# Mamba-2 layer on one core: both batches' hs turned by SBUF transfers and VectorE, scaled on GpSimd

## What was changed

The transposes of batch 1 on TensorE go; batch 1 takes the same way as batch 0, with `hs_pre`, `hs_rows`, semaphores and the square order of its own. The product with dt moves from VectorE to GpSimd for both batches. On TensorE the states move from behind two projections to behind three. The orders of VectorE (batch 1's convolution ahead of the first carry), ScalarE (states' copies and silus) and of the transfers change with it: stores first, then rows, hs, growth rows, weights, and the loads for the last stage at the end of the step.

```diff
-                    def spread(t):
+                    def spread(t, b):
-                        after(sp, "hs_ready", 2 * t)
+                        after(sp, "hs_ready", 2 * t + b)
                         if t:
-                            sp.wait_ge(hs0_turned, t)
+                            sp.wait_ge(hs_turned[b], t)
                         for j in range(SQS):
-                            sp.dma_start(hs_rows[bass.ts(j, SQ)], hs[:, t % 2, 0, bass.ts(j, NC * SQ)]).then_inc(hs_spread, 16)
+                            sp.dma_start(hs_rows[bass.ts(j, SQ), b], hs[:, t % 2, b, bass.ts(j, NC * SQ)]).then_inc(hs_spread[b], 16)
...
                     for n in range(1, TILES + 2):
-                        if n < TILES:
-                            for b in reversed(range(BATCH)):
-                                cs_for(n, b)
                         if n >= 2:
                             for b in range(BATCH):
                                 store(n - 2, b)
+                        if n < TILES:
+                            for b in range(BATCH):
+                                cs_for(n, b)
+                            for b in range(BATCH):
+                                spread(n, b)
+                            for b in range(BATCH):
+                                growth(n, b)
+                        if n + 2 <= TILES:
+                            load_pair(sp, G + n + 2)
                         if n - 2 == TILES - BODY + HALF:
                             ... (o_half, w_out)
                         if n - 2 == TILES - BODY + HALF + 1:
                             ... (g_first, gated_dram)
-                        if n < TILES:
-                            growth(n, 0)
-                            spread(n)
-                            growth(n, 1)
-                        if n + 2 <= TILES:
-                            load_pair(sp, G + n + 2)
...
@block.tensor
-                    def turn_hs(t, b):
-                        u = t * 2 + b
-                        after(pe, "hs_ready", u)
-                        after(pe, "prev_steps", u - 2)
-                        for c in range(NC):
-                            last = pe.transpose(turn_bank[b][:, c], hs[:, t % 2, b, bass.ts(c, CH)], ident[:])
-                        last.then_inc(hs1_turned, 1)
...
-                    turn_hs(0, 1)
                     for n in range(1, TILES + 1):
                         for b in range(BATCH):
                             if n < TILES:
                                 fill(n, 0, b)
-                        if n == TILES:
-                            fill(n - 1, 1, 0)
+                        fill(n - 1, 1, 0)
                         for b in range(BATCH):
                             states(n - 1, b)
-                        for b in range(1 if n == TILES else 0, BATCH):
-                            fill(n - 1, 1, b)
+                        fill(n - 1, 1, 1)
                         for b in range(BATCH):
                             outputs(n - 1, b)
-                        if n < TILES:
-                            turn_hs(n, 1)
...
@block.scalar
-                        for b in range(BATCH):
-                            first_state(n - 1, b)
                         exps(n - 1, 1)
+                        first_state(n - 1, 0)
                         if n < TILES:
-                            silu_hs(act, n, n % 2, 0)
+                            silu_hs(act, n, hs_pre[:, 0], 0)
+                        first_state(n - 1, 1)
+                        if n < TILES:
                             after(act, "filled", 2 * n - 1)
                             if n >= 2:
                                 act.wait_ge(gate_filled, (n - 1) * 2)
                             split_hi(act, n + 1 + G, (n + 1) % 2)
+                            silu_hs(act, n, hs_pre[:, 1], 1)
                         for b in range(BATCH):
                             silu_gate(n - 1, b)
                         if n < TILES:
-                            silu_hs(act, n, n % 2, 1)
                             exp_table()
...
@block.vector
-                        square_hs(n - 1)
                         for b in range(BATCH):
-                            scale_hs(n - 1, b)
+                            square_hs(n - 1, b)
                         if n < TILES:
-                            conv(dve, n, n, 0)
+                            conv(dve, n, hs_pre[:, 0], 0)
                         mix(n - 1, 0)
-                        for b in range(BATCH):
-                            carry(n - 1, b)
+                        if n < TILES:
+                            conv(dve, n, hs_pre[:, 1], 1)
+                        carry(n - 1, 0)
                         mix(n - 1, 1)
-                        if n < TILES:
-                            conv(dve, n, n, 1)
+                        carry(n - 1, 1)
...
@block.gpsimd
+                    def scale_hs(t, b):
+                        pool.wait_ge(hs_turned[b], t + 1)
+                        pool.tensor_tensor(by_head(xd[:, b]), by_head(xd[:, b]),
+                                           head(dt[:, NC * b:NC * (b + 1)], t).to_broadcast([P, NC, 2, HD]),
+                                           ALU.mult).then_inc(s["xd_ready"], 1)
...
                         for b in range(BATCH):
+                            scale_hs(n - 1, b)
                             decay(n - 1, b)
+                        after(pool, "m_ready", 2 * (n - 1))
                         for b in range(BATCH):
-                            if b:
-                                after(pool, "m_ready", 2 * (n - 1))
                             scale_c(n - 1, b)
```

More of the change, by code:

```diff
@@ L198, in layer_kernel @@
             hs = sb("hs", [P, 2, BATCH, SEQ])
-            hs_pre = sb("hs_pre", [P, SEQ])
-            hs_rows = sb("hs_rows", [P, P // SQ, NC * SQ])
             two = ExitStack()
@@ L271, in layer_kernel, with conv, silu_hs @@
             by_block = lambda a: a.rearrange("p (j x) -> p j x", j=SQS)
-            def hs_raw(par_t, b):
-                return hs[:, par_t, b] if b else hs_pre[:]
-            def conv(dve, t, q, b):
+            def conv(dve, t, pre, b):
                 u = t * 2 + b
                 dve.wait_ge(s["tap0"], at("tap0", u))
-                taps_rest(dve, hs_raw(q % 2, b), hs_bank[:, b], par_of(t), s["taps"], at("taps", u - 1))
-            def silu_hs(act, t, par_t, b):
+                taps_rest(dve, pre, hs_bank[:, b], par_of(t), s["taps"], at("taps", u - 1))
+            def silu_hs(act, t, pre, b):
                 u = t * 2 + b
                 act.wait_ge(s["taps"], at("taps", u))
-                if b:
[L287 to L290, removed]
+                after(act, "skip_added", u - 4)
+                act.activation(by_square(hs[:, t % 2, b]), in_order(pre), ACT.Silu).then_inc(s["hs_ready"], 1)
             fill_bank = [bank[:, f] for f in range(4)]
@@ L511, in _ @@
                     act.wait_ge(s["filled"], at("filled", b))
-                    tap_first(act, hs_raw(0, b), hs_bank[:, b], par_of(0), s["tap0"])
+                    tap_first(act, hs[:, 1, b], hs_bank[:, b], par_of(0), s["tap0"])
                 keep_b(G - 1)
                 for b in range(BATCH):
-                    silu_hs(act, 0, 0, b)
+                    silu_hs(act, 0, hs[:, 1, b], b)
             @block.vector
@@ L628, in _ @@
                 for b in range(BATCH):
-                    conv(dve, 0, 0, b)
+                    conv(dve, 0, hs[:, 1, b], b)
                 keep(G - 1)
@@ L760, in layer_kernel @@
                 prev = sb("prev", [P, BATCH, NC - 1, P])
+                hs_pre = sb("hs_pre", [P, BATCH, SEQ])
+                hs_rows = sb("hs_rows", [P, BATCH, P // SQ, NC * SQ])
                 rows_loaded = [sem(f"rows_loaded{b}") for b in range(BATCH)]
                 grow_loaded = [sem(f"grow_loaded{b}") for b in range(BATCH)]
[L763 to L766, removed]
+                y_bank = [by_square(bank[:, 4 + b]) for b in range(BATCH)]
+                hs_spread = [sem(f"hs_spread{b}") for b in range(BATCH)]
+                hs_turned = [sem(f"hs_turned{b}") for b in range(BATCH)]
+                state_bank = [bank[:, 6 + b].rearrange("p (c l) -> p c l", l=CH) for b in range(BATCH)]
                 head = lambda a, t: a[:, :, bass.ds(t * 2, 2)].rearrange("p c (h o) -> p c h o", o=1)
@@ L803, in store @@
                         sp.wait_ge(s["gated"], at("gated", t * 2 + b))
-                        sp.dma_start(gated_dram[t, :, bass.ts(b, SEQ)], yg[:, b] if b else gate[:, t % 2, b]).then_inc(gated_stored[b], 16)
-                    def spread(t):
-                        after(sp, "hs_ready", 2 * t)
+                        sp.dma_start(gated_dram[t, :, bass.ts(b, SEQ)], gate[:, t % 2, b]).then_inc(gated_stored[b], 16)
+                    def spread(t, b):
+                        after(sp, "hs_ready", 2 * t + b)
                         if t:
-                            sp.wait_ge(hs0_turned, t)
```

(29 more changed lines are left out.)

## What the kernel has to compute

```python
proj = hidden_states @ in_proj_w.T
gate, hBC, dt = jnp.split(proj, [INTER, INTER + CONV_DIM], axis=-1)
hBC = silu(causal depthwise conv of 4 taps(hBC) + conv_b)
hs, Bx, Cx = jnp.split(hBC, [INTER, INTER + G * N], axis=-1)
dt = jax.nn.softplus(dt + dt_bias)
D_res = D[None, None, :, None] * hs
X = (hs * dt[..., None]).reshape(b, nchunk, CH, H, P)
M = Gm * Lmat                                   # Gm = C B^T, Lmat = exp(segsum(A dt))
Y_diag = jnp.einsum('bclsh,bcshp->bclhp', M, X)
states = jnp.einsum('bclhn,bclhp->bchpn', B_decay, X)
new_states = recurrence over the chunks(states)
Y_off = jnp.einsum('bclhn,bchpn->bclhp', Cc, prev_states) * sdo[..., None]
y = (Y_diag + Y_off).reshape(b, L, H, P) + D_res
xg = y.reshape(b, L, INTER) * jax.nn.silu(gate)
return (xg * grouped rms * norm_weight) @ out_proj_w.T
```

## Where the time went without the edit

| what | value |
|---|---|
| time, median of 3 (lowest, highest) | 1585.77 us (1585.52, 1587.12) |
| the profiled execution: time / span | 1583.12 us / 1581.4 us |
| granted TensorE clock, mean | 0.996 |
| busy over the span: PE / DVE / ACT / POOL | 1554.3 / 1234.1 / 1195.7 / 718.1 us |
| busy share: PE / DVE / ACT / POOL | 98 / 78 / 76 / 45 % |
| share of time with DMA on queue q1 (of 16 engines) | 53.6 % |
| busy from 600.00 to 616.07 us, about one step: PE / DVE / ACT / POOL | 16.07 / 12.67 / 14.42 / 10.23 us |

### Its profile

How to read it: one execution, slowest core, us unless ns; L and a number is a source line. 1 busy time by engine, 2 the same in 40 slices (tenths; PEclk the granted TensorE clock), 3 DMA queues, 4 the chain that set the end, 5 groups by cost and what they waited for, 6 DMA issues and landing times. The chain is left out here.

```text
span 1581.4 us, 28296 instructions
## 1 busy us (share of the span) xinstructions
PE 1554.3 (98%) x10108; PEld 1311.5 (83%) x10108; DVE 1234.1 (78%) x2055; ACT 1195.7 (76%) x2300; POOL 718.1 (45%) x506
## 2 busy tenths in 40 slices
PE   8999999999999999999999999999997999999999
PEld 6788788888888888888888888888885888888887
DVE  5877688787787877787787878787877988888884
ACT  4675598989898989888998989898997545444441
POOL 2243266666666666666666666666665000000000
PEclk9999999999999999999999999999998999999999
DMA  3022275657666665756576665657576744334411
GB/s 130 28 93 67 82 212 177 214 184 208 192 197 203 186 214 179 212 177 215 179 215 185 205 195 192 208 181 219 171 237 190 296 160 147 121 133 160 160 53 54
DMA packets 162779, 270.19 MB, mean 171 GB/s; under 512 B 12880, under 2 KB 81616, under 8 KB 160464
## 3 DMA queue, kind: packets, MB, share of 16 engines
q1 hardware_dynamic: 162640, 268.39, 53.6%
HBM read 212.76 MB, written 38.80 MB: 159 GB/s over the span
## 5 line engine op out<-in xcount | busy, mean ns | idle before, releaser
L61 PE MATMUL bank<-x_hi,w_hi 128*128 128x512 f32 x1152 | 462.3, 401 | 0.0
L63 PE MATMUL bank<-x_hi,w_lo 128*128 128x512 f32 x1152 | 450.0, 391 | 0.0
L62 PE MATMUL bank<-x_lo,w_hi 128*128 128x512 f32 x1152 | 449.8, 390 | 0.0
L915 ACT ACTIVATE em<-rows,cs_tok 128x128 f32<-128x128 f32 x1024 | 311.9, 389 | 5.9 <-DMA rows<-cs_rows 5.9
L1086 POOL TENSOR_TENSOR cg<-grow,c_ch 128x768 f32<-128x768 f32 x128 | 235.9, 1843 | 76.1 <-DVE em L1009 74.5
L159 POOL TENSOR_TENSOR w_lo<-w_raw,w_hi 128x1024 fp32r<-128x1024 f32 x73 | 174.4, 2389 | 204.9 <-ACT w_hi L155 202.5
L63 PEld LDWEIGHTS bank<-x_hi,w_lo 128*128 128x128 f32 x1152 | 216.7, 188 | 45.9
L61 PEld LDWEIGHTS bank<-x_hi,w_hi 128*128 128x128 f32 x1152 | 217.3, 189 | 41.2 <-issue 0.5
L62 PEld LDWEIGHTS bank<-x_lo,w_hi 128*128 128x128 f32 x1152 | 217.4, 189 | 41.1 <-issue 0.5
L1009 DVE TENSOR_TENSOR em<-em,cb 128x1024 f32<-128x1024 f32 x128 | 185.9, 1452 | 0.0
L883 PE MATMUL bank<-em,xd 128*64 128x128 f32 x2048 | 180.5, 276 | 1.3 <-issue 1.1
(11 more groups left out here) (183 smaller groups left out, 2849.5 us busy)
## 6 DMA issues: line engine op xcount, KB each, us to landing
rows<-cs_rows SPq DMA_DIRECT2D x128, 512.0 KB, 5.1
grow<-cs_grow SPq DMA_DIRECT2D x128, 384.0 KB, 6.0
w_raw<-w_pairs SPq DMA_DIRECT2D x73, 512.0 KB, 5.6
g_raw<-gated SPq DMA_DIRECT2D x15, 2048.0 KB, 8.2
hs_rows<-hs SPq DMA_DIRECT2D x256, 64.0 KB, 4.6
gated<-gate SPq DMA_DIRECT2D x64, 256.0 KB, 6.0
gated<-yg SPq DMA_DIRECT2D x64, 256.0 KB, 6.1
cb<-w_out SPq DMA_DIRECT2D x16, 1024.0 KB, 5.0
```

What stands on the lines that cost most here:

```text
L61: pe.matmul(out, a_hi, b_hi, start=first, stop=False)
L62: pe.matmul(out, a_hi, b_lo, start=False, stop=False)
L63: return pe.matmul(out, a_lo, b_hi, start=False, stop=last)
L915: act.activation(em[:, b, h, c], rows[:, b, h, bass.ts(c, CH)], ACT.Relu, scale=-1.0, bias=cs_at(t, b, c, h)).then_inc(s[DROPS[b]], 1)
```

## A guess before measuring

The prediction took TensorE, never idle in the tiles' stage at 16.07 us a step, as the bound. It summed 1585.8 - 26 (transposes) - 3 (loads) + 1.5 (last step) + 5 (loop) to about 1563 us, between 1553 and 1582.

## Timing with the edit

New time over old: 0.9898, so faster.

The changed kernel takes 1569.69 us (median of 4, 1569.4 to 1570.69), the kernel before 1586.28 us in the same comparison (median of 4, 1585.52 to 1587.12). The ratio is 0.9898, with a 95% interval from 0.9883 to 0.9914: 16.6 us are gone. The profiled executions differ by less, 1583.12 and 1570.69 us, with spans of 1581.4 and 1569.0 us (12.4 us apart), since one was on the fast side of its kernel and the other on the slow side of its own. What follows is worked out from the spans.

A forecast was written before the change was run, and what follows sets the result against it.

The forecast's parts named there:

- four transposes less on TensorE per step: Tiles' stage: batch 1's transposes leave the never idle TensorE, 0.41 us a step over 63 steps, 26 us gained.
- The loop through batch 1's transfers gives back 5 us: Each tiles' step: hs of batch 1 comes late, loop needs 15.7 to 15.9 us; likeliest 0.08 us a step lost.
- GpSimd takes the product with dt and keeps up: Tiles' steps: GpSimd takes two products, estimated 1.3 us each, and stays below 13 us of a 15.7 us step.
- States behind three projections hide the longer way: Tiles' steps: states issued behind three projections give batch 1's longer way 2.7 us more.
- The loads behind hs save 3 us, the last step's longer way costs 1.5: Stage's end: moved last-stage loads take most of a 3.9 us wait for xd; less hiding work costs 1 to 2 us.
- The ends: Outside the steady steps: the sum's terms of 3 us saved by moved loads and 1.5 us lost in the last step.
- The named way to the other side: Every tiles' step: batch 1's transfers land some 2 us later, VectorE stalls, step about 16.3 us, 1598 us; slower 0.12.

## Looking back

### Why the prediction was right, and where it was off

The kernel went from 1586.28 to 1569.69 us, ratio 0.9898 (0.9883 to 0.9914). The forecast was 1563 us, within 1553 to 1582, so direction and range held; it was 6.7 us too low.

- **Main cause: four transposes less on TensorE per step. Right, but sized a fifth too large.** TensorE worked without a gap in the tiles' stage, so what left it was to shorten the step. With those transposes alone put back into the changed kernel, read by nobody, the step went from 15.71 back to 16.07 us and the time from 1569.7 to 1590.1 us. The forecast sized the term as 0.41 us x 63 = 26 us; it measured 0.353 us x 61 steps = 21.5 us. The 0.41 us was the distance from the first transpose to the next projection; the gap from outputs to projection did shrink by that much (0.73 to 0.32 us), but the step as a whole shrank by 0.06 less. The traces show where: the 12 matmuls of the first projection take 2.89 us straight behind the outputs and 2.83 us behind the transposes (medians from 400 to 1150 us). Why is not settled.
- **The loop through batch 1's transfers gives back 5 us: wrong, it gave back nothing.** The forecast feared that they would land too late for VectorE. The median of one transfer is 2.2 us instead of 4.6, now that hs is issued ahead of the growth rows (that the order is the reason was not tested by itself), and TensorE was busy for 749.90 of the 750 us from 400 to 1150.
- **GpSimd takes the product with dt and keeps up: right,** and the products were cheaper than the estimate, 1.05 against 1.3 us. It matters: with them back on VectorE alone the kernel took 1577.9 us, 8.2 more.
- **States behind three projections hide the longer way: not needed in the steady part.** With the states behind two projections again the time was 1571.1 us, an interval that overlaps the changed kernel's.
- **The loads behind hs save 3 us, the last step's longer way costs 1.5: this step failed.** The stall at the last step but one did vanish (5.1 us with its slow clock). But the 2 MB of weights, now issued last in one step, came straight ahead of the rows and hs that the very last step needs, and that step has one projection to hide them behind: 8.4 us lost where 1.5 was forecast. With that load one step later alone the kernel took 1563.5 us, 6.2 less.
- **The first step: left out of the sum, put at nothing without a reason.** All eight hs transfers stand ahead of the first rows, ScalarE waited 8.5 us for these, and TensorE idled 6.25 us: 3.8 us lost. With the rows first alone the kernel took 1564.1 us, 5.6 less.

That the forecast came so near is in part luck. For the steady part it had 26 - 5 = 21 us of gain, and 21.5 were measured, because two errors cancel: the gain of the transposes was taken 4.5 us too large, and a loss of 5 us never came. The ends it had at a gain of 1.5 us; in the traces they lose 7.1 (8.4 + 3.8 - 5.1), and that is the miss.

The named way to the other side, transfers that land late and stall every step, did not occur.

### What to carry to other kernels

When one engine works without a gap, the gain of taking work off it can be read as a step length times the number of steps, and confirmed by putting that work back with no reader. Then go through the first and the last step by hand: they have less work to hide a longer way behind, and a reordered queue moves its waits there. "Last in this step" is "first ahead of the next": a large load belongs behind the last transfers that anything waits for.

### What the runs showed of the hardware

- Four 128x128 float32 transposes cost TensorE 0.353 us of a step, 0.09 each, while each shows a length of 0.287 us on average. The Trainium skill, "TensorE: Matmul & The Clock Gate", section "Part 4: PE-mode transpose", gives about 275 ns for a bf16 one in one kernel's context; the float32 ones here are near it in length (0.287 us), and the cost in a row of them is a third of that.
- The clock costs more than the idle time alone. After 6.25 us of idle the first outputs began at the lower level, 1.2 GHz (1.12 us against 0.66 for the same group; the mean granted clock was 0.62 from 200 to 205 us and 0.70 from 205 to 210). The stall of 3.25 us near the end of the tiles' stage in the kernel before lengthened its step by 5.1 us, with a mean granted clock of 0.83 from 1190 to 1200 us.
- 256 transfers more between SBUF tiles raised the mean busy share of the DMA engines only from 0.64 to 0.69 (400 to 1150 us), and each landed sooner than before (2.2 us against 4.6, medians). Before, the growth rows of batch 0 were issued 2.0 us ahead of the first of them and still under way; with 2 MB of weights ahead, near the end of the changed kernel's stage, they took 4.4 to 8.6 us. Without those weights ahead, in the run with that load alone moved, the same eight took 2.1 to 3.3.
